# Slots of the first sweep by longest free, and the first chunks of tile 0 ahead of the last squares

## The chip, the cores and the metric

The kernel runs on one NeuronCore of a Trainium2 chip. The metric is the time on the device in microseconds (us). The engines are TensorE (PE; its weight loads are PEld), VectorE (DVE), ScalarE (ACT), GpSimd (POOL) and SyncE (SP). SP only issues DMAs here. An engine works through its own instructions in order; between engines only semaphores keep order.

## What is computed

A graph layer over 8192 nodes with 128 features. `A` is a full 8192 x 8192 matrix in float32, 268 MB.

```python
h   = relu(layernorm(x))
d   = 1 / sqrt(rowsum(A))
z   = leaky_relu(d * (A @ (d * h)) @ W1 + b1, 0.1)
d2  = |z_i|^2 + |z_j|^2 - 2 z_i . z_j          # 8192 x 8192
S   = exp(-sqrt(max(d2, 0) + 1e-10) / 2)
S   = S where it is one of the 4 largest of its row, else 0
A2  = S + A
out = x + (1/sqrt(rowsum(A2)) * (A2 @ (1/sqrt(rowsum(A2)) * h)) @ W2 + b2)
```

## The kernel before

`A` is stored transposed in 16 x 16 blocks of 128 x 2048 float32 (1 MB each). A block belongs to a slab (512 rows of `A`, 0 to 15) and to a quad `q` (512 columns).

**First sweep** (`sweep1`). All 256 blocks are read, slab by slab. VectorE adds the 16 blocks of a slab into `acc` (L928 for the first two, L932 for the others), folds the sum (L945, L949), and TensorE makes row sums of it (L1141). When the row sums of slab `t` are known, `degrees(t)` computes `d` for these 512 nodes and scales `hw1` by it (L908). That is done in slab `t + 1`, after the add of position 4. From then on TensorE can multiply a block (slab, t) by `hw1` (L1156, `product`): eight records a block. So each slab reads, in the order that `order1` gives, first the quads that are `later` (only added now, and read again in the second sweep) mixed with those that are `known` (added and multiplied), and then up to three that are `kept`: they are added now, and keep their place in SBUF until `hw1` of their quad is ready, in the next slab or a later one. TensorE takes the kept products of quad `t - 1` at position `KEPT_AT` = 5 of slab `t`, one after another. In the first four slabs the layer norm and `h @ W` are made as well: VectorE centres and scales `x` (after position 3 the variance, after position 6 the scaling), and TensorE does four `prepare` (L1130, L1134, in turns with ACT) at position 5, behind the kept products and ahead of the known one of that position.

The blocks go to ten places (slots): 0 to 3 are `ring`, 4 to 7 `kept_low`, 8 and 9 `kept_high` (those two for the earlier slabs only). `slots1` picks a slot for each load ahead of time. It counts in loads: a `later` block is taken to be free 3 loads on, a `known` one 5, a `kept` one after its product. SP issues the loads in order (L465). Ahead of each it waits for the add, and the product if there is one, of the block that was in that slot before (`wait_alone`, L372).

**Second sweep** (L458 for its loads). The 108 blocks not multiplied so far are read again into the four slots of `ring`. ACT rounds each into `a_hi` (L706), VectorE makes the rest `ring_lo` (L959), TensorE multiplies both (L1184 to L1190, `split_product`), into bank `slab % 4`; bank 4 has `d` as a row. When a slab is finished, `z_of` (VectorE, L988 to L994) makes `z_slab`, ACT makes `z_hi` and `zsq` (L727, L728), VectorE `z_lo` (L999). Two blocks later TensorE makes the squares' sums (`squares`, L1199 to L1201, banks 5 and 6), and ACT and VectorE split them in three bfloat16 parts in `nsq` (`split_squares`: L714 to L723 on ACT, L970 to L978 on VectorE). For the last slab all this comes after the last block.

**Distances and third sweep.** For each of 64 tiles of 128 rows TensorE makes six chunks (`chunk(t, c)`, L1239 to L1246; three slabs each, the last two chunks two), into banks 0 to 2 and 3 to 5 in turns. ACT saves each (L803) to `row0` or `row1`, and VectorE takes the eight largest of the row and their places (MAX8 L1067, FIND_INDEX8 L1072). `chunk` of tile 0 waits for `z_made` and `sq_lo_made` of the slabs that it reads. From tile 12 on TensorE also multiplies blocks of the third sweep by `w` between the chunks (`product3`, banks 6 and 7); the last blocks are multiplied after tile 63, and the gathered rows are added.

Of the kernel before, what the change touches and what calls it, by code (L numbers as in the profile page):

```python
# [56 lines left out]
def build(nc, x, at_blocks, w1, b1, w2, b2, out, w_table, hw2_table, partials):  # L57
# [48 lines left out]
    def slots1():  # L106

        free_at = [0] * SLOTS
        slots = []
        for i, (t, pos, q, kind) in enumerate(loads1):  # L110
            busy_to = q + 1 if kind == "kept" else t
            usable = range(RING if i >= READS1 - RING else SLOTS if busy_to < LOW_SLOTS_UNTIL - 1 else 8)
            slot = min(usable, key=lambda x: (max(free_at[x], i), x))
            free_at[slot] = {"later": i + 3, "known": i + 5, "kept": (q + 1) * QUADS + KEPT_AT + 5}[kind]
            slots.append(slot)
        return slots
# [55 lines left out]
    with ctx:  # L172
# [210 lines left out]

        def split2(k):
            return k, 16 * (loads_in(k % RING) + k // RING + 1), k % RING, k

        def slot3(k):

# [215 lines left out]
        def _(act):  # L604
# [105 lines left out]
            def split_squares(slab):  # L710

                wait_alone(act, sq_ps, slab + 1)
                here = slice(slab % QT * 32, slab % QT * 32 + 32)
                nc.scalar.activation(sq_hi[here, :], bank(5)[here, :], ACT.Copy).then_inc(sq_hi_made, 1)  # L714
                nc.scalar.activation(nsq_col[:, slab * QT:(slab + 1) * QT], bank(6)[:, 0:QT],
                                     ACT.Copy).then_inc(sq_col_made, 1)
                act.wait_ge(sq_hi_made, slab + 1)
                if slab:
                    act.wait_ge(sq_lo_made, slab)
                nc.scalar.activation(parts_sq[here, :], sq_hi[here, :], ACT.Copy,  # L720
                                     scale=row_is[here, 0:1]).then_inc(sq_picked, 1)
                act.wait_ge(sq_rest, slab + (1 + TURN))
                nc.scalar.activation(sq_mid[here, :], rest[here, :], ACT.Copy).then_inc(sq_mid_made, 1)  # L723
# [7 lines left out]
            for k in range(READS2 + 4):  # L731
                if k < READS2:
                    high_parts(split2(k))
                if k - 3 in start2[1:]:
                    split_squares(start2.index(k - 3) - 1)
                if k == 1:
                    root_of(SLABS - 1)
                if k == 4:
                    y_high(SLABS - 1)
                if k - 1 in start2:  # L740
                    slab = start2.index(k - 1)
                    if slab:
                        z_parts(slab - 1)
                    if slab < SLABS:
                        if slab:
                            act.wait_ge(z_scaled, slab)
                        act.wait_ge(d_row_ps, slab + (1 + TURN))
                        nc.scalar.activation(d_row[:, :], bank(4), ACT.Copy).then_inc(d_row_made, 1)
# [39 lines left out]
            for t in range(TILES):  # L788
# [11 lines left out]
                for c, size in enumerate(CHUNKS):  # L800
# [3 lines left out]
                                         bank(GROUP_BANKS * (n % 2), size), ACT.Identity, scale=2.0,  # L804
                                         bias=nsq_col[:, t:t + 1]).then_inc(score_saved, 1)
                    start += size
                    for part in range(EARLY_PARTS):
                        if n == RUNS[part][0] * NCHUNKS - AHEAD - 2:
                            w_high(part)
# [57 lines left out]
        def _(dve):  # L867
# [96 lines left out]
            def split_squares(slab):  # L964
                here = slice(slab % QT * 32, slab % QT * 32 + 32)
                if slab:
                    dve.wait_ge(sq_lo_made, slab)
                dve.wait_ge(sq_hi_made, slab + 1)
                dve.wait_ge(sq_col_made, slab + 1)
                nc.vector.tensor_tensor(rest[here, :], bank(5)[here, :], sq_hi[here, :],  # L970
                                        ALU.subtract).then_inc(sq_rest, 1)
                dve.wait_ge(sq_picked, slab + 1)
                dve.wait_ge(sq_rest, slab + (1 + TURN))
# [6 lines left out]
                                               ALU.mult, ALU.add).then_inc(sq_lo_made, 1)  # L980

            def z_of(slab):
                up = bank(slab % 4)
                dve.wait_ge(d_row_made, slab + (1 + TURN))
                products_done(dve, start2[slab + 1])
                if slab:
# [130 lines left out]
        def _(pe):  # L1117
# [77 lines left out]
            def squares(slab):  # L1195

                pe.wait_ge(zsq_made, slab + 1)
                pe.wait_ge(sq_rest, slab + TURN)
                nc.tensor.matmul(bank(5), neg_half[:, :], zsq[:, :], start=True, stop=True)  # L1199
                for c in range(QT):  # L1200
                    ins = nc.tensor.matmul(bank(6)[:, c:c + 1], zsq[:, c * P:(c + 1) * P], neg_one[:, 0:1],  # L1201
                                           start=True, stop=True)
                ins.then_inc(sq_ps, 1)

            pe.wait_ge(partial_saved, SLABS)
            for k in range(READS2 + 2):
                if k < READS2:
                    slab, q = blocks2[k]
                    first, last = k == start2[slab], k + 1 == start2[slab + 1]
# [1 line left out]
                        pe.wait_ge(y_lo_made, k + 1)  # L1211
                    if first and slab >= 4:
                        pe.wait_ge(z_scaled, slab - 3)
                    split_product(bank(slab % 4), y_hi, y_lo, q, split2(k), first, last)
                    if first:
                        pe.wait_ge(diag_made, slab + 1)
                        pe.wait_ge(d_row_made, slab + TURN)
# [57 lines left out]
            def product_late(k):  # L1275
# [13 lines left out]
                                           stop=last and c == QT - 1)  # L1289
                ins.then_inc(late_done, 1)  # L1290

            pe.wait_ge(z_scaled, SLABS)
            pe.wait_ge(d_row_made, SLABS + TURN)
            pe.wait_ge(sq_rest, SLABS + TURN)
            pe.wait_ge(sq_col_made, SLABS)
            for n in range(TILES * NCHUNKS):
                chunk(*divmod(n, NCHUNKS))
                for k in beside[n]:
                    product3(k)
# [43 lines left out]
```

## Time and profile before

| | |
|---|---|
| time, median of 3 runs | 2954.79 us (2951.08 to 2956.77) |
| the profiled execution: time, span | 2960.62 us, 2958.7 us |
| first sweep, until its last fold | 0 to 821 |
| second sweep | 821 to 1187 |
| first MAX8 of tile 0 | 1214.3 |
| PE busy | 2670.2 us, 90% |
| DVE busy | 2278.3 us, 77% |
| ACT busy | 1312.4 us, 44% |
| mean granted TensorE clock | 0.961 |
| DMA | 719 MB, 243 GB/s over the span |

Times in the rows are us from the start of the span. A timeline row has the start, the length, the engine and line, the operation, `out<-in`, how many records are merged in it (x24), and in brackets how long the engine stood idle before it and what ended that. SPq is SP's queue of instructions. In the rows of stretches each engine has its busy time and its number of records; then come the granted TensorE clock as a share of full speed (0.5 is 1.2 GHz, 1.0 is 2.4 GHz), the share of time in which the 16 DMA engines were busy, and GB/s.

### The profile page before, as it was taken

To read this page: it belongs to the slowest core of one execution; us is meant where nothing else is said; L and a number is where in the kernel's file an instruction comes from. 1 tells how busy PE (TensorE), PEld (TensorE's weight loads), DVE (VectorE), ACT (ScalarE), POOL (GpSimd) and SP (SyncE) were. 2 spreads that over 40 slices of the span, in tenths; PEclk is the share of its full clock that TensorE was granted. 3 is DMA by queue.
4 is the path that set the end of the run, shared out by engine and by line. 5 is a ranking of instruction groups with operands and counts; after the bars stand their busy time and mean duration, and the time that the engine had idled before them with its cause. 6 is when DMAs were issued, how large, how long until landed. Compare 5 with 4: busy or idle time off the path is not lost. (4 is left out here: it accounts for less than half of the span.)

```text
span 2958.7 us, 26036 instructions
## 1 busy us (share of the span) xinstructions
PE 2670.2 (90%) x9906; PEld 1671.5 (56%) x9906; DVE 2278.3 (77%) x1116; ACT 1312.4 (44%) x1545; POOL 1096.0 (37%) x677
## 2 busy tenths in 40 slices
PE   2365778999999998888999999999999999899997
PEld 1232333444477776555677777777777777644443
DVE  7887777778899999699887897877978879722233
ACT  1120000000067777445666666766666666512121
POOL 0000000000000000000666666776666666667773
PEclk8687889999999999999999999999999999999999
DMA  9878988889988886100445544555554545699993
GB/s 342 327 284 341 364 347 348 342 316 373 358 331 340 329 314 257 42 0 8 159 169 171 167 148 158 175 165 170 174 160 149 179 156 161 233 346 396 396 389 139
DMA packets 154156, 719.07 MB, mean 243 GB/s; under 512 B 16561, under 2 KB 55730, under 8 KB 74674
## 3 DMA queue, kind: packets, MB, share of 16 engines
q1 hardware_dynamic: 99314, 659.73, 59.1%
q0 software_dynamic: 17408, 33.57, 5.0%
q10 hardware_dynamic: 37312, 24.12, 2.7%
q8 instruction: 79, 1.29, 0.2%
q14 instruction: 43, 0.35, 0.0%
HBM read 683.80 MB, written 33.55 MB: 242 GB/s over the span
## 5 line engine op out<-in xcount | busy, mean ns | idle before, releaser
L579 POOL TENSOR_TENSOR ring_lo<-ring,a_hi 128x1024 fp32r<-128x1024 f32 x320 | 769.2, 2435 | 604.6 <-ACT a_hi L779 604.6
L803 ACT ACTIVATE row<-psum,nsq_col 128x1536 f32<-128x1536 f32 (+1 forms) x384 | 536.6, 1400 | 474.2 <-PE psum L1246 438.3
L1067 DVE MAX8 v_all<-row 128x8 f32<-128x8192 f32 x64 | 556.2, 8691 | 204.9 <-ACT row L803 204.9
L1072 DVE FIND_INDEX8 i_all<-v_all,row 128x8 uint32<-128x8192 f32 x64 | 555.8, 8685 | 0.0
L1239 PE MATMUL psum<-z_hi 128*128 128x512 f32 x1024 | 428.0, 418 | 27.2 <-ACT row L803 25.3
L560 POOL TENSOR_TENSOR diag<-ident,deg 128x512 f32<-128x512 f32 x16 | 27.0, 1685 | 1134.6 <-PE psum L1218 1049.4
L1240 PE MATMUL psum<-z_lo,z_hi 128*128 128x512 f32 x1024 | 404.9, 395 | 0.0
L1156 PE MATMUL psum<-ring,hw 128*128 128x512 f32 x656 | 304.1, 621 | 53.1 <-DVE hw L908 52.4
L932 DVE TENSOR_TENSOR acc<-acc,ring 128x2048 f32<-128x2048 f32 x117 | 268.8, 2297 | 82.8 <-DMA ring<-at_blocks 79.6
L779 ACT ACTIVATE a_hi<-ring 128x1024 fp32r<-128x1024 f32 x320 | 319.8, 1048 | 6.8 <-PE psum L1271 6.4
L1243 PE MATMUL psum<-z_hi,z_lo 128*128 128x512 f32 x1024 | 298.1, 393 | 0.0
L597 POOL DMA_INDIRECT gat<-w_table,i_all x256 | 244.5, 955 | 84.3 <-issue 77.1
L1265 PE MATMUL psum<-a_hi,w_part_hi 128*128 128x512 f32 x640 | 267.7, 418 | 2.2 <-ACT a_hi L779 2.2
L959 DVE TENSOR_TENSOR ring_lo<-ring,a_hi 128x1024 fp32r<-128x1024 f32 x216 | 261.4, 1264 | 9.1 <-ACT a_hi L706 7.9
L1239 PEld LDWEIGHTS psum<-z_hi 128*128 128x128 f32 x1024 | 193.3, 189 | 114.0 <-issue 48.9
L1156 PEld LDWEIGHTS psum<-ring,hw 128*128 128x128 f32 x656 | 129.3, 199 | 218.5 <-issue 161.2
L1266 PE MATMUL psum<-a_hi,w_part_lo 128*128 128x512 f32 x640 | 252.3, 394 | 0.0
L706 ACT ACTIVATE a_hi<-ring 128x1024 fp32r<-128x1024 f32 x216 | 213.2, 1049 | 36.1 <-DMA ring<-at_blocks 29.1
L932 DVE TENSOR_TENSOR acc<-acc,kept_low 128x2048 f32<-128x2048 f32 x78 | 178.7, 2291 | 61.5 <-DMA kept_low<-at_blocks 59.5
L1243 PEld LDWEIGHTS psum<-z_hi,z_lo 128*128 128x128 f32 x1024 | 194.4, 190 | 42.5
L1240 PEld LDWEIGHTS psum<-z_lo,z_hi 128*128 128x128 f32 x1024 | 194.1, 190 | 34.6
L1156 PE MATMUL psum<-kept_low,hw 128*128 128x512 f32 x400 | 192.0, 631 | 20.7 <-DMA kept_low<-at_blocks 20.7
(131 smaller groups left out, 3196.1 us busy)
## 6 DMA issues: line engine op xcount, KB each, us to landing
ring<-at_blocks SPq DMA_DIRECT2D x431, 1024.0 KB, 5.1
kept_low<-at_blocks SPq DMA_DIRECT2D x96, 1024.0 KB, 7.3
ring_more<-at_blocks SPq DMA_DIRECT2D x64, 1024.0 KB, 20.7
kept_high<-at_blocks SPq DMA_DIRECT2D x29, 1024.0 KB, 8.4
partials<-part_out POOLq DMA_DIRECT2D x64, 256.0 KB, 4.7
hw_table<-hw_out ACTq DMA_DIRECT2D x4, 1024.0 KB, 9.6
partials<-part_out SPq DMA_DIRECT2D x16, 256.0 KB, 5.5
gat<-x ACTq DMA_DIRECT2D x16, 256.0 KB, 29.1
```

The lines of the kernel that those rows point to most:

```text
L579: nc.gpsimd.tensor_tensor(ring_lo[:, k % RING, here], block[:, here], high3(k, hf).bitcast(f32), ALU.subtract).then_inc(pool_lo_made, 1)
L779: nc.scalar.activation(high3(k, hf), block3(k)[:, hf * HALF:(hf + 1) * HALF], ACT.Copy).then_inc(hi_made, 1)
L803: nc.scalar.activation(rows[t % 2][:, start * SLAB:(start + size) * SLAB], bank(GROUP_BANKS * (n % 2), size), ACT.Identity, scale=2.0, bia ...
L932: nc.vector.tensor_tensor(acc[:, :], acc[:, :], block1(begin + pos), ALU.add).then_inc(added, 1)
L959: nc.vector.tensor_tensor(ring_lo[:, this[2], here], ring[:, this[2], here], a_hi[:, (HALVES * this[2] + hf) % HIGHS, :].bitcast(f32), ALU ...
L1067: nc.vector.max(v_all[:, t, :], rows[t % 2][:, :]).then_inc(max_found, 1)
L1072: nc.vector.max_index(i_all[:, t, :], v_all[:, t, :], rows[t % 2][:, :]).then_inc(row_free, 1)
L1156: ins = nc.tensor.matmul(bank(slab % OPEN_BANKS), hw1[:, q * QT + c, :], block1(i)[:, c * SLAB:(c + 1) * SLAB], start=m == first1[slab] an ...
L1239: nc.tensor.matmul(dst, z_hi[:, here], z_hi[:, cols], start=True, stop=False)
L1240: nc.tensor.matmul(dst, z_hi[:, here], z_lo[:, cols], start=False, stop=False)
L1243: nc.tensor.matmul(bank(GROUP_BANKS * (n % 2) + j - start), z_lo[:, here], z_hi[:, cols], start=False, stop=False)
L1265: nc.tensor.matmul(dst, v_hi[:, t, :], cols, start=first and hf == 0 and c == 0, stop=False)
```

## The change

The tie between free slots in `slots1` goes to the one that has been free longest, in place of the one with the lowest number. The order of the loads and products is the same.

The last slab of z is summed in bank 5 in place of bank 3. The squares go to banks 6 and 7 in place of 5 and 6; as bank 7 had the row sums, the squares of slab 0 now wait for `rowsum_saved`. The squares of the last slab leave the loop of the second sweep. TensorE now does after the last block: chunk 0 of tile 0 (which needs the z of slabs 0 to 2 only), chunk 1 once the last slab's sum is read, the squares of the last slab, and chunks 2 to 5. ACT splits the last slab's squares after its save of chunk 1. TensorE's wait for the split (`sq_rest`, `sq_col_made`) moves behind tile 0.

```diff
-            slot = min(usable, key=lambda x: (max(free_at[x], i), x))
+            slot = min(usable, key=lambda x: (max(free_at[x], i), free_at[x]))
...
+        def sum_bank(slab):
+
+            return slab % 4 if slab < SLABS - 1 else 5
...
-                nc.scalar.activation(sq_hi[here, :], bank(5)[here, :], ACT.Copy).then_inc(sq_hi_made, 1)
-                nc.scalar.activation(nsq_col[:, slab * QT:(slab + 1) * QT], bank(6)[:, 0:QT],
+                nc.scalar.activation(sq_hi[here, :], bank(6)[here, :], ACT.Copy).then_inc(sq_hi_made, 1)
+                nc.scalar.activation(nsq_col[:, slab * QT:(slab + 1) * QT], bank(7)[:, 0:QT],
...
-                if k - 3 in start2[1:]:
+                if k - 3 in start2[1:-1]:
                     split_squares(start2.index(k - 3) - 1)
...
                     start += size
+                    if n == 1:
+                        split_squares(SLABS - 1)
...
-                up = bank(slab % 4)
+                up = bank(sum_bank(slab))
...
                 pe.wait_ge(zsq_made, slab + 1)
+                if slab == 0:
+                    pe.wait_ge(rowsum_saved, 1)
                 pe.wait_ge(sq_rest, slab + TURN)
-                nc.tensor.matmul(bank(5), neg_half[:, :], zsq[:, :], start=True, stop=True)
+                nc.tensor.matmul(bank(6), neg_half[:, :], zsq[:, :], start=True, stop=True)
                 for c in range(QT):
-                    ins = nc.tensor.matmul(bank(6)[:, c:c + 1], zsq[:, c * P:(c + 1) * P], neg_one[:, 0:1],
+                    ins = nc.tensor.matmul(bank(7)[:, c:c + 1], zsq[:, c * P:(c + 1) * P], neg_one[:, 0:1],
...
-            for k in range(READS2 + 2):
+            for k in range(READS2 + 1):
...
-                    split_product(bank(slab % 4), y_hi, y_lo, q, split2(k), first, last)
+                    split_product(bank(sum_bank(slab)), y_hi, y_lo, q, split2(k), first, last)
...
+            pe.wait_ge(z_scaled, SLABS - 1)
+            chunk(0, 0)
             pe.wait_ge(z_scaled, SLABS)
             pe.wait_ge(d_row_made, SLABS + TURN)
+            chunk(0, 1)
+            squares(SLABS - 1)
+            for c in range(2, NCHUNKS):
+                chunk(0, c)
+            assert not any(beside[:NCHUNKS])
             pe.wait_ge(sq_rest, SLABS + TURN)
             pe.wait_ge(sq_col_made, SLABS)
-            for n in range(TILES * NCHUNKS):
+            for n in range(NCHUNKS, TILES * NCHUNKS):
                 chunk(*divmod(n, NCHUNKS))
```

## Rows read from the trace of the kernel before

**Rows 1.** waits of SP's DMA queue in the first sweep (us, times, longest)

```profile
SPq L372 <- PE psum L1156: 304.9, 98, 20.7
```

**Rows 2.** busy time by stretch: slabs 1, 12 and 13 of the first sweep

```profile
core 0: us, PE busy (x) PEld busy (x) DVE busy (x) ACT busy (x) POOL busy (x), PEclk, DMA share, GB/s
68.00:121.60 53.60, 21.95 (x72) 14.12 (x72) 47.37 (x30) 11.61 (x20) 2.65 (x1) 0.72 0.84 319
632.20:682.00 49.80, 49.75 (x118) 22.49 (x119) 37.62 (x23) 3.44 (x7) 0.00 (x0) 0.97 0.85 334
682.00:727.80 45.80, 45.80 (x114) 20.77 (x113) 37.66 (x24) 1.40 (x3) 0.00 (x0) 1.00 0.97 370
```

**Rows 3.** timeline of VectorE, L908 only (start, us, engine, line)

```profile
88.24 0.69 DVE L908 TENSOR_TENSOR hw<-hw,deg 128x512 f32<-128x512 f32 x1
...
141.60 0.69 DVE L908 TENSOR_TENSOR hw<-hw,deg 128x512 f32<-128x512 f32 x1
...
193.73 0.69 DVE L908 TENSOR_TENSOR hw<-hw,deg 128x512 f32<-128x512 f32 x1
...
256.87 0.69 DVE L908 TENSOR_TENSOR hw<-hw,deg 128x512 f32<-128x512 f32 x1
...
401.47 0.69 DVE L908 TENSOR_TENSOR hw<-hw,deg 128x512 f32<-128x512 f32 x1
...
446.96 0.69 DVE L908 TENSOR_TENSOR hw<-hw,deg 128x512 f32<-128x512 f32 x1
...
497.25 0.69 DVE L908 TENSOR_TENSOR hw<-hw,deg 128x512 f32<-128x512 f32 x1
...
544.34 0.69 DVE L908 TENSOR_TENSOR hw<-hw,deg 128x512 f32<-128x512 f32 x1
...
644.82 0.69 DVE L908 TENSOR_TENSOR hw<-hw,deg 128x512 f32<-128x512 f32 x1
```

**Rows 4.** busy time by stretch: hand-over, first tiles, last stage

```profile
1190.00:1197.00 7.00, 3.79 (x11) 2.70 (x12) 1.69 (x3) 3.02 (x6) 0.00 (x0) 0.57 0.12 49
1214.30:1300.00 85.70, 76.75 (x334) 48.86 (x333) 85.53 (x15) 41.62 (x30) 0.00 (x0) 0.96 0.00 0
2700.00:2800.00 100.00, 100.00 (x264) 46.78 (x263) 30.18 (x25) 19.12 (x64) 75.93 (x80) 1.00 1.02 397
```

**Rows 5.** timeline of TensorE and SP in slab 8

```profile
448.40 10.46 PE L1156 MATMUL psum<-ring,hw 128*128 128x512 f32 x24
...
458.97 7.53 SPq L465 DMA_DIRECT2D ring<-at_blocks  x4
```

**Rows 6.** timeline of SP and VectorE in slab 3

```profile
224.53 0.33 SPq L465 DMA_DIRECT2D kept_low<-at_blocks  x1
...
230.78 2.29 DVE L932 TENSOR_TENSOR acc<-acc,kept_low 128x2048 f32<-128x2048 f32 x1 [17.47 <-DMA kept_low<-at_blocks]
```

**Rows 7.** timeline of TensorE in slab 2

```profile
165.73 7.03 PE L1156 MATMUL psum<-kept_low,hw 128*128 128x512 f32 x16
```

**Rows 8.** timeline of SP at the second sweep's first loads

```profile
815.77 29.32 SPq L458 DMA_DIRECT2D ring<-at_blocks  x10
```

**Rows 9.** timeline from the last product of z to the first MAX8

```profile
1187.28 0.69 DVE L988 TENSOR_TENSOR u_sum<-psum,xu 128x512 f32<-128x512 f32 x1
...
1191.27 2.08 PE L1199 MATMUL psum<-zsq,neg_half 128*128 128x512 f32 x2 [4.60 <-ACT zsq L728]
...
1196.79 0.77 PE L1239 MATMUL psum<-z_hi 128*128 128x512 f32 x1 [1.94 <-DVE rest L970]
...
1201.46 1.54 ACT L803 ACTIVATE row<-psum,nsq_col 128x1536 f32<-128x1536 f32 x1 [4.22 <-PE psum L1246]
...
1204.07 1.54 ACT L803 ACTIVATE row<-psum,nsq_col 128x1536 f32<-128x1536 f32 x1 [1.06 <-PE psum L1246]
...
1214.28 8.70 DVE L1067 MAX8 v_all<-row 128x8 f32<-128x8192 f32 x1 [15.98 <-ACT row L803]
```

More of the change, by code:

```diff
@@ L969, in split_squares @@
                 dve.wait_ge(sq_col_made, slab + 1)
-                nc.vector.tensor_tensor(rest[here, :], bank(5)[here, :], sq_hi[here, :],
+                nc.vector.tensor_tensor(rest[here, :], bank(6)[here, :], sq_hi[here, :],
                                         ALU.subtract).then_inc(sq_rest, 1)
```

## The prediction

> **What bounds the kernel now.** I read the waits of SP's DMA queue first. In the first sweep it spent 304.9 us waiting for TensorE's products at L1156, more than for anything else [rows 1]: many loads are late because their slot is still held. The stretches of the slabs come next [rows 2]. In slab 1 VectorE is busy for 47.4 of 53.6 us and the DMA engines for 84%. In slab 13 TensorE is busy for all 45.8 us (13 products) and DMA for 97%; slab 12 has 14 products, and TensorE is busy for all 49.8. There nothing is to be won.
>
> As a clock of the sweep I take the instruction that scales `hw1` at L908, after the add of position 4 [rows 3]: the kept products of its slab wait for it. I call its start y1 in slab 1, y2 in slab 2 and so on. The intervals are 53.4, 52.1, 63.1, 144.6 (y4 to y7, three slabs), 45.5, 50.3, 47.1 and 100.5 (y10 to y12). A block of 1,048,576 bytes takes 2.8 us at the 370 GB/s of slab 13 [rows 2], and 16 take 45.3; so an interval has up to 18 us of waiting or of another engine's work.
>
> After the sweeps, from 1214 on, VectorE is busy for 85.5 of 85.7 us (five tiles), later TensorE for 100 of 100, and the last stage has DMA at a share of 1.02 [rows 4]. Nothing there waits for a point fixed in time, so what starts tile 0 earlier arrives at the end in full.
>
> **Part A: the slots.** The number of loads, adds and products stays; only which earlier block a load must wait for changes. I wrote both lists out from the code of `slots1`. Before, ties went to the lowest slot, and 78 loads take over a slot that was filled 3 loads earlier. Now ties go to the slot longest free: 18 such loads remain, and most stand 6 to 9 behind. That is the gain. But the kept blocks' slots are also handed on in another order:
>
> (1) Loads that wait for the last of a slab's kept products. TensorE takes these in program order, so such a load waits for all three, and SP, which issues in order, has every later load behind it. Its position was 15 in slabs 4 and 5, 12 in slabs 6 and 7, 10 in slab 8, 14 in slab 9. It becomes 11, 10, 10, 11, 10, 10. Slab 8 shows the price, since it has position 10 already [rows 5]: the three products end at 448.40 + 10.46 = 458.86, the load goes at 458.97, and y9 is at 497.25, 38.3 us later, an interval of 50.3. Each position later takes one block off: 47.5 at position 11, 44.7 at 12, which is under what DMA needs anyway. So y4 to y7 becomes 47.5 + 50.3 + 50.3 = 148.1, and 149.6 with 1.5 for slab 4, whose clock is lower (+5.0); y7 to y8 47.5 (+2.0); y8 to y9 stays; y9 to y10 50.3 (+3.2). Together +10.2.
>
> (2) Slab 3. The load of position 12 waits for the known product (3,1), which stands behind four `prepare` on TensorE: SP goes on at 224.53, and VectorE's next add is at 230.78, 6.2 later, after 17.47 us of idling [rows 6]. Now it is the load of position 15 that waits for that product. Three blocks more are in by then: 3 x 2.8 = -8.4.
>
> (3) Slab 2. Here the same wait is new. The load of position 13 takes the slot of the known block of position 5, whose product stands behind the `prepare`s of slab 2. In the trace it is the first half of a pair that starts at 165.73 and takes 7.03 [rows 7], so it ends at 169.2, 27.6 after y2. With 0.2 to the issue that is 27.8, and from issue to add it is 6.2 [rows 6]. Then comes VectorE's own work up to y3. It is busy for 47.4 in such a slab [rows 2], 34.3 of it fifteen adds of 2.29; of the other 13.1, one pass (2.5) lies ahead of position 13. So 10.6 and seven adds, 26.6, with gaps of a tenth 27.2. 27.8 + 6.2 + 27.2 = 61.2 against 52.1: +9.1. Bounds: 0, if TensorE's chain is covered as now, and +12.
>
> (4) Slabs 0 and 1. Slots 3 to 9 come into use at once. VectorE's idling in slab 1 is 53.6 - 47.4 = 6.2 [rows 2]; DMA needs 16 blocks and a store of 1 MB, 17 x 2.8 = 48.1. y1 to y2 becomes 48.5 (-4.9). y1 itself comes 4 earlier (bounds 0 and 6, from the same idling of the nearest slab). Together -8.9.
>
> (5) Slabs 10 to 12. Before, in all three, position 10 waited for the last kept product or for one behind it. Now positions 12 to 14 do. What is left is TensorE's own work, 45.8 us for 13 products [rows 2] with 0.7 of slack each: y10 to y12 93 (-7.5). Slab 12 has its 14 products as before, and from there on nothing changes.
>
> (6) The hand-over to the second sweep. Its second load now waits for the last block of the first sweep; before that was the third load. SP stands at L458 from 815.77 on [rows 8]. One block of 2.8 may be late, or none, as the second sweep's first instructions are short of other things too. I take the middle, +1.5.
>
> A: 10.2 - 8.4 + 9.1 - 8.9 - 7.5 + 1.5 = -4.0. These are differences of large waits, so the bounds are wide: -23 if (1) and (3) cost nothing, +8 if (4) and (5) give half and (3) its most.
>
> The Trainium skill ("DMA: Bandwidth & Descriptors", Specifications) gives a limit of about 358 GB/s from HBM per core. By that a block would take 2.93 us, 16 of them 46.9, and slabs near 47 could not be made shorter. The trace disagrees, with 370 GB/s in slab 13 and 397 in 2700 to 2800 [rows 2, 4], and the measurement decides.
>
> **Part B: tile 0 in the wait.** Now [rows 9]: the last slab's products end at 1187.2. TensorE does the squares from 1191.27, after `zsq`, waits for `rest`, and starts tile 0 at 1196.79. ACT's first two saves are at 1201.46 and 1204.07. VectorE's first MAX8 starts at 1214.28 after 15.98 us of idling.
>
> After: chunk 0 needs nothing that is not there at 1187.2. A chunk of three slabs takes 2.6 at full clock (the distance of the saves). So chunk 0 until 1189.9; chunk 1, whose bank 5 VectorE reads until 1188.0, until 1192.5; the squares, 3.6 now and 1.9 at full clock, until 1194.4; chunks 2 and 3 until 1197.0 and 1199.6; chunks 4 and 5, two slabs each, until 1201.5 and 1203.4. ACT has `z_hi` and `zsq` until 1191.2 as now, then saves of 1.54 until 1192.8 and 1194.4, then the split of the squares, 2.4 by the present distance, until 1196.8. The split is queued ahead of chunk 2's save, but chunk 2 is done at 1197.0 only, so it costs nothing; if it took 3 longer, everything behind it would. Saves until 1198.6, 1201.2, 1202.7 and 1204.6. MAX8 at 1204.7 instead of 1214.3: -9.6. The moved banks cost nothing: slab 0's squares wait for `rowsum_saved`, which comes ten blocks earlier, and the third sweep uses banks 6 and 7 from tile 12 on only. Next is late what was late before, VectorE's 17.1 us per tile.
>
> The granted clock was 0.57 of full in 1190 to 1197 [rows 4], 1.2 GHz for most of it, after TensorE had stood still between the last product and the squares. If it fell in the new order too, a chunk took 4.7 (1196.79 to 1201.46) [rows 9], and MAX8 came at 1216, 2 later than now. As TensorE is at work from 1187.2 on, I take the full clock. The Trainium skill ("TensorE: Matmul & The Clock Gate", What's actually happening) has idling bring the throttle and activity release it; by that rule the sum stays, by a clock that stayed low it would be +2 for B.
>
> **Sum.** -4.0 - 9.6 = -13.6. On the profiled execution's own 2960.62 (span 2958.7) that is 2947.0. The three runs shown have a median of 2954.79, 5.8 lower; I forecast 2954.8 - 13.6 = 2941.2, 2941.
>
> **Rivals.** (R1) The deeper queue keeps DMA saturated and the kept waits cost little: A is -20 to -45 (every interval up to slab 11 at 45.3 to 48), and with B 2900 to 2925, in the middle 2912. For it: 60 short distances go, and slab 1 has DMA at 84%. Against: slab 8's rows. (R2) A nets to nothing, B works: 2945 (up to 2950). For it: TensorE bounds the sweep from slab 10 on, while the waits of (1) and (3) are certain by the order of the code. (R3) Slower. TensorE idles longer ahead of the kept products, its clock is at 1.2 GHz when y comes in slabs 5 to 9, and three products take 20 instead of 11.9: 8 in each of five slabs, +40, in all 2981. For it: the granted clock is 0.72 in slab 1, where TensorE waits most [rows 2]. Against: slab 8 has this very wait, and its three products took 10.46, full clock [rows 5]. It decides from three such slabs of the five on. (R4) B doesn't do what it says, since squares, split and saves queue behind each other on ACT: -3 instead of -9.6, 2947.
>
> **Chances.** Forecast 0.45, R1 0.17, R2 0.17, R3 0.09, R4 0.12. 0.2%, 5.9 us, is about what can be told from no change. Faster by more than that: forecast 0.42, R1 0.17, R2 0.07, R4 0.08, in all 0.74. Slower: R3 0.09, the rest 0.01, 0.10. The same: 0.16. The range takes in the upper half of R1, R2 and R4 and leaves R3 out: 2914 to 2957.
>
> **What would show it.** In the first sweep: y2 near 133 but y3 near 193 as now; y4 8 to 9 earlier; y4 to y7 near 150; y10 to y12 near 93; the second sweep's loads at L458 from 811 on instead of 815.8. SP waits in slab 2 once for L1156 by over 8 us. Then, from the last slab's products to the first MAX8, 17.5 us instead of 27.1, and from there on all as before. (1) is wrong if y4 to y7 stays at 145 or below, (3) if y2 to y3 stays at 52; the half on the clock in B is wrong if the first two chunks of tile 0 stand 4.7 apart instead of 2.6.

## The result, and the profile after

| | median | runs | ratio to before, 95% |
|---|---|---|---|
| before, same chip | 2955.42 us | 4 | |
| after | 2937.74 us (2933.45 to 2943.09) | 4 | 0.9943 (0.9928 to 0.9958) |
| after, a second time | 2936.80 us | 6 | 0.9931 (0.9915 to 0.9948) |

The change makes the kernel 17.7 us faster (21.8 in the second measurement, against a before of 2958.61 taken beside it). The forecast was 13.6 us and a time of 2941. The profiled execution of after took 2943.09 (span 2941.1), that of before 2960.62 (span 2958.7). The two traces differ by 17.6 in their spans, as the medians do; each is some 5 us above its median.

In after.py the lines named here stand 4 to 8 further down: L908 is L914, L928 L934, L932 L938, L1156 L1162, L803 L807, L1067 L1073. First the clock of the sweep, as in [rows 3]; here y1 to y4, y10, y12 and y16 of the timeline of VectorE in the kernel after:

```profile
96.68 0.69 DVE L914 TENSOR_TENSOR hw<-hw,deg 128x512 f32<-128x512 f32 x1
...
146.06 0.69 DVE L914 TENSOR_TENSOR hw<-hw,deg 128x512 f32<-128x512 f32 x1
...
207.83 0.69 DVE L914 TENSOR_TENSOR hw<-hw,deg 128x512 f32<-128x512 f32 x1
...
263.82 0.69 DVE L914 TENSOR_TENSOR hw<-hw,deg 128x512 f32<-128x512 f32 x1
...
543.72 0.69 DVE L914 TENSOR_TENSOR hw<-hw,deg 128x512 f32<-128x512 f32 x1
...
632.33 0.69 DVE L914 TENSOR_TENSOR hw<-hw,deg 128x512 f32<-128x512 f32 x1
...
822.52 0.69 DVE L914 TENSOR_TENSOR hw<-hw,deg 128x512 f32<-128x512 f32 x1
```

Against before (y10, y12 and y16 were at 544.34, 644.82 and 832.96), each difference split into the steps of the prediction:

| stretch | before | after | change | forecast |
|---|---|---|---|---|
| start to y1 | 88.2 | 96.7 | **+8.4** | -4.0 |
| y1 to y2 | 53.4 | 49.4 | -4.0 | -4.9 |
| y2 to y3, step (3) | 52.1 | 61.8 | +9.6 | +9.1 |
| y3 to y4, step (2) | 63.1 | 56.0 | -7.2 | -8.4 |
| y4 to y10, step (1) | 287.5 | 279.9 | **-7.6** | +10.2 |
| y10 to y12, step (5) | 100.5 | 88.6 | **-11.9** | -7.5 |
| y12 to y16 | 188.1 | 190.2 | +2.1 | 0 |
| y16 to the last sum of z, step (6) | 354.3 | 356.4 | +2.0 | +1.5 |
| to the first MAX8, part B | 27.0 | 16.3 | -10.7 | -9.6 |
| from there to the end | 1744.4 | 1745.9 | +1.5 | 0 |

The row of step (1) is less sure than it looks. b_only, an experiment below, has the old list of slots and shows 281.6 from y4 to y10:

```profile
258.72 0.69 DVE L914 TENSOR_TENSOR hw<-hw,deg 128x512 f32<-128x512 f32 x1
...
540.32 0.69 DVE L914 TENSOR_TENSOR hw<-hw,deg 128x512 f32<-128x512 f32 x1
```

So two profiles of the old list differ by 5.9 here (287.5 and 281.6), and three of the new one show 279.9, 278.2 and 280.4 (after, after_again, a_only). The stretch became 1 to 9 shorter, no more can be said; it did not become 10.2 longer. From y10 to y16 the old list has 288.6 and 289.2 and the new one 278.8, 280.2 and 277.2: there the gain is firm.

The time came out near the forecast because two large errors cancel: the sweep begins 12.4 later than forecast, and its middle, (1), is 17.8 shorter in these two traces (12 against b_only's). That is luck. The experiments are mostly about these two.

The waits of SP's DMA queue in the first sweep of the kernel after (us, times, longest), to be read beside [rows 1]:

```profile
SPq L372 <- PE psum L1162: 384.7, 115, 17.3
SPq L372 <- DVE acc L938: 165.4, 56, 17.2
```

The second line in the kernel before was:

```profile
SPq L372 <- DVE acc L932: 266.5, 74, 8.4
```

Waits for products went up from 304.9 to 384.7, and the sweep is shorter all the same. What fell is the waiting for adds, from 266.5 to 165.4. So the sum of waits on the issuing queue was no price here; it says where the queue stands, and not who is late for it.

The last stretch, part B, in the timeline of TensorE, VectorE and ACT of the kernel after (start, length):

```profile
1178.10 0.39 PE L1247 MATMUL psum<-z_hi 128*128 128x512 f32 x1
...
1178.87 0.69 DVE L994 TENSOR_TENSOR u_sum<-psum,xu 128x512 f32<-128x512 f32 x1
...
1182.72 2.95 ACT L807 ACTIVATE row<-psum,nsq_col 128x1536 f32<-128x1536 f32 x2
...
1183.14 1.12 PE L1207 MATMUL psum<-zsq,neg_half 128*128 128x512 f32 x2
...
1185.69 0.59 ACT L718 ACTIVATE sq_hi<-psum 32x512 bf16<-32x512 f32 x1
...
1188.00 1.55 ACT L807 ACTIVATE row<-psum,nsq_col 128x1536 f32<-128x1536 f32 x1
...
1195.20 8.70 DVE L1073 MAX8 v_all<-row 128x8 f32<-128x8192 f32 x1 [6.16 <-ACT row L807]
```

Chunk 0 starts before VectorE reads the last sum (L994). Both first saves are done at 1185.67, ahead of the split (L718), and VectorE's idling before MAX8 falls from 15.98 [rows 9] to 6.16.

### The profile page after: what moved, and what is told of

It reads as the page before. It is cut to its first block and busy times, and to the rows that moved or that the text cites. A ratio compares the mean times of both kernels' runs of the same rounds, so it can differ in the third digit from the quotient of the medians.

```text
span 2941.1 us, 26036 instructions
## 1 busy us (share of the span) xinstructions
PE 2674.3 (91%) x9906; PEld 1676.4 (57%) x9906; DVE 2276.4 (77%) x1116; ACT 1313.1 (45%) x1545; POOL 1094.6 (37%) x677
## 5 line engine op out<-in xcount | busy, mean ns | idle before, releaser
L807 ACT ACTIVATE row<-psum,nsq_col 128x1536 f32<-128x1536 f32 (+1 forms) x384 | 536.7, 1400 | 469.1 <-PE psum L1254 427.1
L1073 DVE MAX8 v_all<-row 128x8 f32<-128x8192 f32 x64 | 556.2, 8691 | 198.0 <-ACT row L807 198.0
L938 DVE TENSOR_TENSOR acc<-acc,ring 128x2048 f32<-128x2048 f32 x114 | 261.9, 2297 | 75.0 <-DMA ring<-at_blocks 70.9
L1162 PE MATMUL psum<-kept_low,hw 128*128 128x512 f32 x512 | 240.2, 619 | 61.9 <-DVE hw L914 54.5
L1162 PE MATMUL psum<-ring,hw 128*128 128x512 f32 x584 | 279.1, 631 | 15.1 <-DVE hw L914 11.5
L938 DVE TENSOR_TENSOR acc<-acc,kept_low 128x2048 f32<-128x2048 f32 x86 | 197.0, 2291 | 37.5 <-DMA kept_low<-at_blocks 33.5
L1162 PEld LDWEIGHTS psum<-ring,hw 128*128 128x128 f32 x584 | 117.6, 203 | 163.9 <-issue 150.4
```

What stands on the lines that cost most here:

```text
L807: nc.scalar.activation(rows[t % 2][:, start * SLAB:(start + size) * SLAB], bank(GROUP_BANKS * (n % 2), size), ACT.Identity, scale=2.0, bia ...
L938: nc.vector.tensor_tensor(acc[:, :], acc[:, :], block1(begin + pos), ALU.add).then_inc(added, 1)
L1073: nc.vector.max(v_all[:, t, :], rows[t % 2][:, :]).then_inc(max_found, 1)
L1162: ins = nc.tensor.matmul(bank(slab % OPEN_BANKS), hw1[:, q * QT + c, :], block1(i)[:, c * SLAB:(c + 1) * SLAB], start=m == first1[slab] an ...
```

## The experiments

Except for a_only, which starts from before.py, each is after.py with the edit shown; after_again is after.py unchanged. All times of single places come from one profile each. Two profiles of the identical kernel after have spans of 2941.1 and 2932.9, and their last sum of z is at 1178.9 and 1173.2: so a difference of 5 us at a late place of one trace says nothing. y1 to y3 agree within 1.5 in these two, and within 1.7 in before and b_only, which have the same first sweep; y4 to y10 differs by 5.9 between before and b_only.

| kernel | median us | ratio, 95% | span | y1 | y2 | y3 | y4 | y10 | y16 |
|---|---|---|---|---|---|---|---|---|---|
| before | 2955 to 2959 | 1 | 2958.7 | 88.2 | 141.6 | 193.7 | 256.9 | 544.3 | 833.0 |
| after | 2937.7 | 0.9943 (0.9928 to 0.9958) | 2941.1 | 96.7 | 146.1 | 207.8 | 263.8 | 543.7 | 822.5 |
| after_again | 2936.8 | 0.9931 (0.9915 to 0.9948) | 2932.9 | 96.7 | 146.1 | 206.4 | 260.8 | 539.0 | 819.3 |
| a_only | 2943.0 | 0.9951 (0.9932 to 0.9969) | 2942.9 | 97.0 | 146.4 | 207.3 | 262.1 | 542.4 | 819.7 |
| b_only | 2944.8 | 0.9966 (0.9946 to 0.9986) | 2941.1 | 89.7 | 141.7 | 195.4 | 258.7 | 540.3 | 829.5 |
| late_rule | 2928.1 | 0.9896 (0.9856 to 0.9936) | 2923.5 | 88.0 | 141.4 | 193.1 | 253.4 | 533.7 | 812.3 |
| x_on_sp | 2930.8 | 0.9903 (0.9873 to 0.9932) | 2936.4 | 96.6 | 146.0 | 207.6 | 262.6 | 542.9 | 820.3 |
| sq_apart | 2920.4 | 0.9872 (0.9836 to 0.9908) | 2919.0 | 82.6 | 132.0 | 193.6 | 248.8 | 521.2 | 801.4 |
| both_x_sq | 2921.2 | 0.9861 (0.9824 to 0.9899) | 2923.8 | 80.9 | 130.3 | 191.8 | 247.4 | 524.3 | 803.1 |
| sq_swap | 2919.1 | 0.9865 (0.9829 to 0.9900) | 2915.5 | 83.4 | 132.8 | 193.9 | 248.6 | 525.0 | 802.6 |
| rank | 2937.4 | 0.9934 (0.9919 to 0.9950) | 2935.3 | 96.8 | 146.1 | 209.5 | 268.1 | 545.1 | 822.3 |
| less_pe | 2911.0 | 0.9842 (0.9824 to 0.9860) | 2906.6 | 96.7 | 146.1 | 207.9 | 263.6 | 543.4 | 797.1 |
| sq_prep | 2914.9 | 0.9850 (0.9815 to 0.9886) | 2912.1 | 83.1 | 132.5 | 183.6 | 234.5 | 515.0 | 796.2 |
| best | 2907.2 | 0.9824 (0.9807 to 0.9841) | 2905.4 | 83.6 | 133.0 | 184.1 | 233.7 | 509.9 | 788.2 |

**Each part alone.** a_only is before.py with the new key, b_only is after.py with the old one:

```diff
-            slot = min(usable, key=lambda x: (max(free_at[x], i), x))
+            slot = min(usable, key=lambda x: (max(free_at[x], i), free_at[x]))
```

> The kernel before with the new rule for slots alone; chunks, squares and banks as before. If the parts simply add: the last products of z end at 1178 to 1180 as in the changed kernel (8 earlier than the 1187 of before), and the first MAX8 stands 27 us behind them as before; 2955.4 - 8 = 2947. Rival: the two parts help each other (an earlier end of the sweep changes the clock or the loads at the hand-over), then A alone gives 3 or less and it is at 2952 or above.

> The changed kernel with the old rule for slots; chunks, squares and banks as in the changed kernel. If the parts simply add: the sweeps as before (products of z end at 1187), the first MAX8 16.3 us behind them instead of 27, 2955.4 - 10.5 = 2945. Rival: what tile 0 gains is lost again in the DVE-bound tiles 1 to 12 or at tile 12, then 2950 or above.

Measured: A alone 12.9 off its own before (2955.85), B alone 11.0; together 17.7 to 21.8 against 23.9 by adding, equal within the intervals. B was near its price. A gave three times its forecast of 4.0: by the profiles of the two lists, y4 comes 4 later on average, y4 to y10 is some 5 shorter and y10 to y16 some 10. In a_only VectorE stands idle ahead of the first MAX8 as in before:

```profile
1201.69 8.70 DVE L1067 MAX8 v_all<-row 128x8 f32<-128x8192 f32 x1 [16.22 <-ACT row L803]
```

so the 6.16 of after is B's doing alone.

**Why y1 is late.** DMA issues from 0 to 70 us, in the kernel before (what, queue, KB each, median us from issue to landing):

```profile
ring<-at_blocks SPq DMA_DIRECT2D x17, 1024.0 KB, 7.5
...
hw_table<-hw_out ACTq DMA_DIRECT2D x1, 1024.0 KB, 19.9
```

and in the kernel after, where ACT's load of the rest of `x` landed 43.2 us after its issue (32.4 before):

```profile
ring<-at_blocks SPq DMA_DIRECT2D x11, 1024.0 KB, 26.3
...
hw_table<-hw_out ACTq DMA_DIRECT2D x1, 1024.0 KB, 35.8
```

With ten slots in use from the start, a block of `A` lands 26.3 us after its issue and no longer 7.5, and the transfers of ACT's queue land later too, while the DMA engines are busy for 0.98 of these 70 us (0.96 before). That the backlog holds them up is the likely reading; late_rule, below, with the old key in these slabs, has y1 at 88.0 again. The store of `hw2_out` takes 35.8. Who waits for it, in the waits of 0 to 260 us of the kernel after (us, times, longest):

```profile
ACT square L626 <- DMA hw_table<-hw_out: 26.1, 1, 26.1
...
DVE var L941 <- ACT square L626: 13.1, 1, 13.1
```

`square` lies on the same place in SBUF as `hw2_out`, so the Square of slab 1 waits until the store has read it. Before, that wait was 7.9 (5.0 at the longest) and cost VectorE nothing to speak of. Two cures were tried against each other. x_on_sp takes the load of the rest of `x` off ACT's queue and puts it into SP's loop of loads:

```diff
+                if i == 7:
+                    sp.dma_start(xn[:, PREP_TILES:TILES, :],
+                                 x_tiles[:, PREP_TILES:TILES, :]).then_inc(x_rest_loaded, 16)
...
-                    act.dma_start(xn[:, PREP_TILES:TILES, :], x_tiles[:, PREP_TILES:TILES, :]).then_inc(x_loaded, 16)
...
-                        dve.wait_ge(x_loaded, 16 if first else 32)
+                        dve.wait_ge(x_loaded if first else x_rest_loaded, 16)
```

and sq_apart gives `square` a place of its own, so that only the writing of `hw2_out` waits for the store before:

```diff
-            square = at(r2 + 18432, "square", [P, PREP_TILES, D])
+            square = at(r4 + 8192, "square", [P, PREP_TILES, D])
...
+                    if part and j == 0:
+                        wait_alone(act, hw2_stored, part * 16)
...
-                    if t:
-                        wait_alone(act, hw2_stored, t * 16)
                     normalise(t)
```

> The changed kernel with the second load of x (3 MB) issued by SP between the 8th and the 9th block, on the queue of the blocks, in place of ACT's queue. In the changed kernel it lands 43 us after its issue and VectorE waits 5.25 us for it in slab 1, then 13.1 us for Square, which waits for the store of hw2_out. Theory Q: the first wait goes, and the second grows by as much, since the store on ACT's queue is as late as before: L908 in slab 1 at 95 to 97, as now; within 2 of the changed kernel, 2936 to 2940. Rival (x is the wait that matters): y1 at 91, y3 at 202, 2932.

> The changed kernel with a place of its own for the tile square, which shared one with hw2_out; ACT no longer waits for the store of hw2_out before it squares, only before it writes hw2_out again. Theory Q (the ten blocks that SP now has in flight hold up the DMAs of ACT's queue, and the store of hw2_out, landing 35.8 us after its issue where it took 19.9, holds up Square, the variance and so VectorE for 13.1 us in slab 1): that wait goes, L908 in slab 1 comes at about 84 instead of 96.7, and y3 near 195 to 198 instead of 207.8; 2926 to 2930. Rival P (the product wait at position 13 of slab 2 alone, as predicted): y1 moves, y3 does not (206 or more), 2936 to 2939.

x_on_sp left y1 where it was, 96.63, as the theory of the shared place has it. The waits of 0 to 260 us of x_on_sp:

```profile
ACT square L630 <- DMA hw_table<-hw_out: 23.3, 1, 23.3
...
DVE var L945 <- ACT square L630: 15.7, 1, 15.7
```

VectorE waited less for `x` (2.6 in place of 7.9) and more for the Square. Its time of 2930.8 lies 5 under the 2936 to 2940 expected for it; the interval of its ratio just overlaps those of after, so whether the 6 us are real stays open. sq_apart moved y1 by 14.1. Timeline of VectorE in sq_apart, y1 to y4:

```profile
82.57 0.69 DVE L914 TENSOR_TENSOR hw<-hw,deg 128x512 f32<-128x512 f32 x1
...
131.96 0.69 DVE L914 TENSOR_TENSOR hw<-hw,deg 128x512 f32<-128x512 f32 x1
...
193.64 0.69 DVE L914 TENSOR_TENSOR hw<-hw,deg 128x512 f32<-128x512 f32 x1
...
248.83 0.69 DVE L914 TENSOR_TENSOR hw<-hw,deg 128x512 f32<-128x512 f32 x1
```

and the median is 17.3 below after's (2926 to 2930 were expected). The store itself took 52.7 there, longer still. ACT waited 6.4 for it before it wrote `hw2_out` again, and VectorE not at all. With both edits together:

> The kernel sq_apart (square has its own place) with the second load of x on SP's queue as well. Theory Q: VectorE's 4.35 us of waiting for x ahead of slab 1 go, y1 at 78 instead of 82.6; the rest of slab 1 is then held by DMA, so y3 comes 2 to 4 earlier, 2917 to 2920. Rival: the block loads come 8 us later for it in slab 0, and nothing is won, 2921 or above.

The load of `x` on SP gave 1.7 at y1 on top and nothing in the time (2921.2 against 2920.4). The shared place is what made y1 late; the queue of `x` was not.

**Where the deeper queue should begin.** late_rule keeps the old key for the first four slabs:

```diff
-            slot = min(usable, key=lambda x: (max(free_at[x], i), free_at[x]))
+            slot = min(usable, key=lambda x: (max(free_at[x], i), x if t < 4 else free_at[x]))
```

> The changed kernel, with the old rule for loads of slabs 0 to 3 and the new one from slab 4 on. Theory Q and P both: the early slabs are as before, y3 at 193.7, y4 at 257 instead of 263.8, and from there the intervals of the changed kernel; 2937.7 - 7 = 2931. Rival: the new rule's gain from slab 4 on comes from slots that the early slabs left in another state, or is TensorE-bound anyway; then 2935 or above.

Measured 2928.1, 3 under what was expected, and y1 to y3 as before the change (88.0, 141.4, 193.1). So in after the new key cost more than it gave in slabs 0 to 3, and A's gain comes from slab 4 on: y4 to y10 is 280.3 and y10 to y16 278.6. y3 is 193.1 with the old key there and 193.6 in sq_apart with the new one: the gain of (4) and the loss of (3) cancel, as forecast.

sq_prep is sq_apart with a rule against (3): a slot of a known block late in slab 2 or 3 counts as free 8 loads later.

```diff
-            free_at[slot] = {"later": i + 3, "known": i + 5, "kept": (q + 1) * QUADS + KEPT_AT + 5}[kind]
+            free_at[slot] = {"later": i + 3, "known": i + 5, "kept": (q + 1) * QUADS + KEPT_AT + 5}[kind] \
+                + (8 if kind == "known" and t in (2, 3) and pos >= KEPT_AT else 0)
```

> The kernel sq_apart, and slots1 takes a known block of slabs 2 and 3 that stands at position 5 or later to be busy 8 loads longer (as TensorE's prepares stand ahead of its product). By the list no load of slab 2 waits for a product of slab 2 behind the prepares, and none of slab 3 for the product (3,1). Theory P, part (2) and (3) of the prediction: y2 to y3 falls from 61.7 to 48 to 50, y3 to y4 from 55.2 to 47 to 50; 2920 - 18 = 2902. Rival: the kept waits or DMA (with the 1 MB store in each of these slabs) take their place, y3 to y4 stays above 53; 2910 or above.

y2 to y3 fell from 61.7 to 51.1 and y3 to y4 from 55.2 to 50.9. So (3) was a real price of some 10 us, and (2) still had 4 to give. Yet the median is only 5.5 under sq_apart, where 18 were expected. The intervals of the two ratios overlap, though all four times of sq_prep (2914.0 to 2916.8) lie below the four of sq_apart (2917.3 to 2925.5) and of sq_swap (2917.6 to 2921.1, measured beside it). Of the 14.3 that y4 came earlier, y4 to y10 took back 8.2 against sq_apart (280.5 and 272.3), but only 4.1 against sq_swap, which has the same first sweep as sq_apart and shows 276.4. That is within what two profiles of one order differ by, so where these microseconds went stays open. A part went at the hand-over. Timeline of TensorE in sq_prep at the start of the second sweep (in brackets the idling before):

```profile
784.78 0.76 PE L1191 MATMUL psum<-a_hi,y_hi 128*128 128x512 f32 x1 [5.35 <-ACT a_hi L711]
```

The first block of the second sweep had to wait for the last of the first; SP issued it at 778.75 only. The new free times change the choice of slots for every later load, down to the end of the list.

sq_swap is sq_apart with slots 1 and 2 exchanged throughout, so that the second sweep finds another slot free first:

```diff
-        return slots
+        return [{1: 2, 2: 1}.get(s, s) for s in slots]
```

> The kernel sq_apart with the names of slots 1 and 2 exchanged all through the first sweep. Both are in ring, so the first sweep is as before; but the last block of the first sweep is then in slot 2, and the second block of the second sweep, which goes to slot 1, can be loaded at once. Prediction's part (6), the hand-over: ACT's wait of 2.3 us for that block goes and the last products of z end 1.5 to 3 earlier; 2918. Rival: TensorE, which is 5 us behind VectorE at the end of the first sweep, hides it: no change, 2920 to 2921.

2919.1 against 2920.4, y15 to y16 54.9 against 56.2: a difference that this measurement can't tell.

**What (1) costs.** rank counts a kept slot as free later, the later its product stands in its slab, so that no load waits early for the last of them:

```diff
-            free_at[slot] = {"later": i + 3, "known": i + 5, "kept": (q + 1) * QUADS + KEPT_AT + 5}[kind]
+            free_at[slot] = {"later": i + 3, "known": i + 5, "kept": (q + 1) * QUADS + KEPT_AT + 5}[kind] \
+                + (kept_for(q).index(t) if kind == "kept" else 0)
```

> The changed kernel, with a kept block's slot taken to be free one load later for each kept product ahead of its own. By the list the load that waits for the last kept product moves from positions 11, 10, 10, 11, 10, 10 of slabs 4 to 9 to position 15 in each. If part (1) of the prediction holds with its price (a cycle of 50 at position 10), intervals of slabs 5 to 9 fall by 2 to 3 each and the time by 8 to 10: 2928. Rival, from the trace of the changed kernel (intervals of 44.6 to 48 with those waits in place): a block goes in 2.5 us when the queue is full, so the wait is nearly covered and nothing is won; within 3 of after_again.

2937.4 against 2936.8 for after, measured beside it, and y4 to y10 is 277.0 against 278.2 in after_again: the rival was right, and the 8 to 10 expected from (1) did not come. But the equal times are a net. The new free times also move the two loads that wait behind the `prepare`s, by the list from position 13 to 12 in slab 2 and from 15 to 14 in slab 3. In rank's profile y2 to y4 takes 122.0, against 117.8 in after and 114.7 in after_again, and y4 comes 4 to 7 later. So a gain of a few microseconds from slab 4 on may be hidden in it.

The trace of after shows why the waits cost so little, in slab 5, which has position 10. Timeline of TensorE, the kept products first:

```profile
310.16 7.13 PE L1162 MATMUL psum<-kept_low,hw 128*128 128x512 f32 x16 [0.73 <-DVE hw L914]
317.13 10.46 PE L1162 MATMUL psum<-ring,hw 128*128 128x512 f32 x24
```

and of SP's queue:

```profile
320.83 0.33 SPq L469 DMA_DIRECT2D ring<-at_blocks  x1
321.37 1.17 SPq L469 DMA_DIRECT2D kept_low<-at_blocks  x2
```

y5 is at 309.42. The three products end at 317.13 and a third of the next 10.46, 320.6. The load of position 10, which goes to a slot of `ring`, is issued at 320.83, 11.4 after y5; in slab 8 of before it was 12.0 [rows 5]. But y6 is at 355.87, 35.0 after that issue and not 38.3.

Slab 8 of after shows the same: the load of position 10 goes at 461.54, 13.1 after y8, and y9 comes 34.1 after it. The 4.2 that are missing against before lie in VectorE's idling from the late add to y9, 7.0 in before and 2.7 in after. Three of its gaps in the kernel before, timeline of VectorE in slabs 8 and 9:

```profile
472.30 2.29 DVE L932 TENSOR_TENSOR acc<-acc,ring 128x2048 f32<-128x2048 f32 x1 [1.29 <-DMA ring<-at_blocks]
...
478.34 2.29 DVE L932 TENSOR_TENSOR acc<-acc,ring 128x2048 f32<-128x2048 f32 x1 [1.27 <-DMA ring<-at_blocks]
...
493.48 2.29 DVE L932 TENSOR_TENSOR acc<-acc,kept_low 128x2048 f32<-128x2048 f32 x1 [2.52 <-DMA kept_low<-at_blocks]
```

By the old list these three are the only loads of this stretch that take over a slot filled 3 loads earlier. In after they stand 5, 8 and 7 behind, and VectorE idles 0.2 ahead of each of the three adds.

**Who bounds the last slabs.** less_pe leaves out half of TensorE's multiplications for each block (c = 1 and 2) from slab 12 on, so the z of these slabs is not computed in full; loads, adds and waits stay:

```diff
+                    if slab >= 12 and c in (1, 2):
+                        continue
```

> The changed kernel with half of TensorE's multiplications left out for the blocks that slabs 12 to 15 multiply in the first sweep (z of those slabs is not computed in full); loads, adds and all waits as they are. If TensorE is the bound at the end of the first sweep (it ends 5 us behind VectorE's last fold, and its products of slabs 13 to 15 fill every us), the last interval falls from 56.3 to 50 or less and the products of z end 5 to 8 earlier: 2930 to 2932. Rival: loads are the bound there (DMA share 0.96 to 0.98), then the interval from y10 to y16 is unchanged within 3 us and it is at 2936 or above.

2911.0, 20 under what was expected. The last two L914 of less_pe are 44.5 apart and not 56.3:

```profile
752.61 0.69 DVE L914 TENSOR_TENSOR hw<-hw,deg 128x512 f32<-128x512 f32 x1
...
797.07 0.69 DVE L914 TENSOR_TENSOR hw<-hw,deg 128x512 f32<-128x512 f32 x1
```

and the three intervals before that are 40.9, 39.9 and 39.9, where after has 44.8, 43.7 and 45.4. A stretch of 120 us in these slabs (columns as in [rows 2]):

```profile
661.00:781.00 120.00, 89.19 (x180) 35.78 (x180) 112.48 (x69) 4.20 (x9) 0.00 (x0) 0.87 0.97 404
```

DMA moves 404 GB/s here, 2.6 us a block, and intervals of 39.9 are 2.5 us a block. So TensorE, not DMA, bounds slabs 12 to 15 in after, and the bound that DMA sets is lower than the 45.3 of the prediction. A DMA share of 0.97 does not tell the two apart: slab 13 of before had it at 370 GB/s [rows 2].

**A better version.** best is sq_prep with the line of rank:

```diff
-            free_at[slot] = {"later": i + 3, "known": i + 5, "kept": (q + 1) * QUADS + KEPT_AT + 5}[kind]
+            free_at[slot] = {"later": i + 3, "known": i + 5, "kept": (q + 1) * QUADS + KEPT_AT + 5}[kind] \
+                + (8 if kind == "known" and t in (2, 3) and pos >= KEPT_AT else 0) \
+                + (kept_for(q).index(t) if kind == "kept" else 0)
```

> The kernel sq_prep (square has its own place; known blocks behind the prepares taken to be busy longer) with the rule of rank. By the list the second sweep's first two blocks then follow blocks 253 and 254 of the first, where in sq_prep the very first had to follow block 255, the last one. If the hand-over cost sq_prep the 4 us by which its last interval is longer (60.0 against 56.2), they come back: 2910. Rival: TensorE is the bound at the end of the sweep whatever the hand-over: 2914 to 2916, as sq_prep.

> The changed kernel itself, once more, beside the three that follow: 2937 to 2939, its own spread. It is the baseline for rank and less_pe, and says whether x_on_sp at 2930.8 was below it or within its spread.

2907.2: 51 under before and 30 under after, beyond both intervals. Against sq_prep (2914.9) the intervals overlap, though the highest of best's five times (2909.5) lies under the lowest of sq_prep's four (2914.0). The trace shows a smaller gap at the hand-over, and y15 to y16 is 54.5 where sq_prep has 60.0, as was expected:

```profile
777.90 0.47 PE L1192 MATMUL psum<-a_hi,y_hi 128*128 128x512 f32 x1 [1.99 <-ACT a_hi L712]
```

y4 to y10 is 276.2 and y10 to y16 278.3 (sq_prep 280.5 and 281.1). Why the line of rank did nothing alone and perhaps 8 us here is not shown. The hand-over is one candidate. Another is that in sq_prep no load of slab 2 or 3 waits for a product behind the `prepare`s of its own slab, so that the line of rank has no such wait to move forward. Spread is the third.

## Why the prediction was right, and where it was not

**What bounds the sweep.** Right for the gain: the short distances between loads and slots were the cost. In the stretches of the kernel after, about one slab in the middle and the last one (columns as in [rows 2]):

```profile
530.40:572.80 42.40, 42.33 (x101) 19.23 (x102) 37.66 (x24) 1.37 (x3) 0.00 (x0) 0.96 0.98 399
...
754.20:808.90 54.70, 54.70 (x136) 24.68 (x134) 37.74 (x24) 1.40 (x3) 0.00 (x0) 1.00 0.74 278
```

The first has DMA at 0.98 and TensorE busy throughout, so neither of the two stands idle (in the same window of before DMA had 0.84 and 327 GB/s). The second has TensorE at 54.70 of 54.70.

**(1), +10.2, measured -7.6 (-1 to -9 over all profiles): the step that failed.** The wait came as written out (the load goes 11.4 us after y5 and 13.1 after y8; it was 12.0 in slab 8 of before), but its price was mis-sized. The prediction took "38.3 us later" from slab 8 of the old list as the cost of eleven blocks behind one wait. In that list three of the loads behind the wait had short distances as well, and the 2.8 us a block, by which the other positions were priced, came from a slab which TensorE bounds. In after the same slab 8, still at position 10, took 47.1 and not 50.3 (46.5 in after_again and 46.9 in a_only, but 49.5 in b_only with the old list). The trace of slab 8 puts the 4.2 between 38.3 and 34.1 on the gaps ahead of three adds whose loads had short distances. No run took these distances away alone. All six intervals are then 2 to 4 us below the forecast, 17.8 together. The sign named for it, y4 to y7 at 145 or less, came: 140.0. It was a weak sign, since before itself had 144.6 and b_only 139.8. In this R1 was right ("the kept waits cost little"), though its time of 2912 was not.

**The start, part of (4): -4.0 forecast, +8.4 measured.** A missing term. "Slots 3 to 9 come into use at once" was counted as a gain only; what ten blocks in flight do to ACT's two transfers and to the place shared by `square` and `hw2_out` was not looked at, and the prediction's own bound of 0 shows that a loss was held impossible. With that place apart, y1 is 5.7 earlier than before (forecast 4, bounds 0 and 6), y2 at 131.96 (forecast 133) and y3 at 193.64 (forecast 193). The other part, y1 to y2, was 49.4 against 48.5.

**(3), +9.1, measured +9.6,** and (2), -8.4, measured -7.2. Both right in mechanism and size. In slab 2 of the kernel after SP issues the load of position 13, and VectorE adds that block, at:

```profile
174.77 0.33 SPq L469 DMA_DIRECT2D kept_low<-at_blocks  x1
...
180.99 2.29 DVE L938 TENSOR_TENSOR acc<-acc,kept_low 128x2048 f32<-128x2048 f32 x1 [12.96 <-DMA kept_low<-at_blocks]
```

That is 28.7 after y2 (27.8 forecast) and 6.2 later (6.2 forecast). sq_prep, which takes the wait away, takes 10.6 from y2 to y3.

**(5), -7.5, measured -11.9.** The interval of 88.6 lies below TensorE's own 93. The y's are VectorE's, and with the slots spread out (ten of them up to slab 10, then eight) VectorE runs ahead of TensorE; the prediction took the two for one. The last products and the last add of the first sweep, in after and then in before:

```profile
798.56 10.46 PE L1162 MATMUL psum<-ring,hw 128*128 128x512 f32 x24
800.14 2.29 DVE L938 TENSOR_TENSOR acc<-acc,ring 128x2048 f32<-128x2048 f32 x1 [2.48 <-DMA ring<-at_blocks]
...
817.25 3.67 PE L1156 MATMUL psum<-ring,hw 128*128 128x512 f32 x8 [0.57 <-DMA ring<-at_blocks]
817.14 2.29 DVE L932 TENSOR_TENSOR acc<-acc,ring 128x2048 f32<-128x2048 f32 x1 [1.40 <-DMA ring<-at_blocks]
```

TensorE ends 6.6 behind VectorE in after and 1.5 in before. The debt is paid in the last interval, y15 to y16: 56.3 against 45.7. So y10 to y16 is the honest measure: 278.8 against 288.6, -9.8 where -7.5 was forecast. In less_pe, with half of TensorE's work gone, the last interval is 44.5.

**(6), +1.5, measured +2.0,** below what one profile can tell.

**B, -9.6, measured -10.7.** The order of the work was as written out, with chunk 0 and chunk 1 at full clock: TensorE's granted clock from the last products to the first MAX8 of the kernel after is 1.00 (before it was 0.81 over the same piece of work, 1187.3 to 1214.3, and 0.57 in 1190 to 1197, [rows 4]):

```profile
1178.00:1195.20 17.20, 17.20 (x82) 11.46 (x81) 6.20 (x9) 11.45 (x12) 0.00 (x0) 1.00 0.42 123
```

TensorE is busy for all of it. That agrees with the Trainium skill ("TensorE: Matmul & The Clock Gate", What's actually happening), by which idling brings the throttle. All of the gain arrives: from the first MAX8 to the end it is 1745.9 and 1743.4 in the two profiles of after, 1744.4 before. R4 is out: the split ends at 1187.97 and held the save of chunk 2, done at 1187.53, by 0.5, and ACT stood idle for 0.62 ahead of the next save.

**R3,** the clock at the kept products, did not come: over y4 to y10 the mean granted clock is 0.88 in both kernels. **R2** (A nets to nothing) is out by a_only, 0.9951 (0.9932 to 0.9969).

One bound of the prediction was added up wrongly: its own terms for the worst case of A give +7.1, not +8. The range does not hang on it.

## What to carry to other kernels

Deepening the queue of loads was also a change to every other transfer of that time: list each DMA on the other queues, who waits for it and which buffer shares its place, before counting a gain. A price per block read from a slab is good only if the slab is bound by what is priced; take it from a stretch in which nothing else is busy throughout, and take the price of a wait from a place whose neighbours will be as in the new order. Take the same stretch from two profiles before a difference of a few microseconds in it is given a cause. In a timeline of merged rows, look up the single record: the issue that a wait held back can stand inside the row before. Where one engine may run ahead of another by the depth of the buffers, measure to the point at which they meet again.

## What was not expected of the hardware

A 1 MB transfer issued by ACT with SP's queue ten blocks deep took 35.8 us and 52.7 (in sq_apart), against 19.9 with the shallower one, and SP's own blocks 26.3 against 7.5, with DMA at 376 GB/s in place of 357 in the first 70 us. The core's DMA sustained 404 GB/s over 120 us at a share of 0.97, where the prediction had reckoned with 370.
